# Clearing the causal mask in the probabilities on GpSimd instead of adding it on TensorE

### What is the reference?

```python
def _L0_attn_ref(x, W_qkv, W_out):
    qkv = jnp.einsum('btc,fc->btf', x, W_qkv)
    ...
    att = jnp.einsum('bhqd,bhkd->bhqk', q, k) / jnp.sqrt(jnp.float32(D))
    causal = jnp.tril(jnp.ones((T, T), dtype=bool))
    att = jnp.where(causal[None, None], att, -jnp.inf)
    att = jax.nn.softmax(att, axis=-1)
    out = jnp.einsum('bhqk,bhkd->bhqd', att, v)
    out = out.transpose(0, 2, 1, 3).reshape(B, T, C)
    return jnp.einsum('btc,oc->bto', out, W_out)
```

### Which lines change?

In turns 0 to 6 the eight diagonal steps have no mask product. When both halves of a step's exponentials are there, GpSimd sets the part above the diagonal to zero, in the first 128 queries of all four heads, in one instruction. The values product and the addition of such a step wait for that instruction. The last turn keeps its mask products.

```diff
+    DIAGONAL = [j * P >= c * C for c, j, q0, nq in STEPS]
+    CLEARED = [sum(DIAGONAL[:s + 1]) for s in range(NS)]
+    def cleared_by_pool(i):
+        return i < TURNS - 1
+    def wait_probs(eng, i, s):
+        if DIAGONAL[s] and cleared_by_pool(i):
+            eng.wait_ge(probs_cleared, i * CLEARED[-1] + CLEARED[s])
+        else:
+            eng.wait_ge(probs_made, i * 2 * NS + 2 * s + 2)
...
     def add_probs(eng, i, s):
-        eng.wait_ge(probs_made, i * 2 * NS + 2 * s + 2)
+        wait_probs(eng, i, s)
...
+        def clear_probs(i, s):
+            block = probs[:, PROBS_SLOT[s], :, 0:P]
+            pool.wait_ge(probs_made, i * 2 * NS + 2 * s + 2)
+            pool.affine_select(out=block, in_=block, compare_op=ALU.is_ge, fill=0.0, base=0,
+                               pattern=[[0, GH], [1, P]], channel_multiplier=-1).then_inc(probs_cleared, 1)
...
         def attend_slot(i, s, slot):
             if (s, slot) == ATTN_AT:
                 normalise(i, 0)
+            if s < NS and slot == 2 and DIAGONAL[s] and cleared_by_pool(i):
+                clear_probs(i, s)
             if s < NS and slot == 2 and STEPS[s][1] > 0 and not added_by_vector(i):
                 add_probs(pool, i, s)
...
         def values(i, s):
-            pe.wait_ge(probs_made, i * 2 * NS + 2 * s + 2)
+            wait_probs(pe, i, s)
...
-                diagonal = j * P >= c * C
+                diagonal = DIAGONAL[s] and not cleared_by_pool(i)
                 mm = pe.matmul(scoresT[hp][:, h2, 0:nq], k_stack[u][0:3 * HD + 2, h, j * P:(j + 1) * P],
                                q_stack[u][0:3 * HD + 2, h, q0:q0 + nq], start=True, stop=not diagonal)
                 if diagonal:
                     mm = pe.matmul(scoresT[hp][:, h2, 0:P], identb[:, :], mask_queries[:, :],
                                    start=False, stop=True)
```

More of the change, by code:

```diff
@@ L221, in attend @@
     probs_made = sem("probs_made")
+    probs_cleared = sem("probs_cleared")
     values_made = sem("values_made")
```

### What did one profiled run look like?

How to read it: one execution, slowest core, us unless ns; L and a number is a source line. 1 busy time by engine, 2 the same in 40 slices (tenths; PEclk the granted TensorE clock), 3 DMA queues, 4 the chain that set the end, 5 groups by cost and what they waited for, 6 DMA issues and landing times. The chain is left out here.

```text
span 931.4 us, 11724 instructions
## 1 busy us (share of the span) xinstructions
PE 768.7 (83%) x4182; PEld 447.5 (48%) x4197; DVE 657.1 (71%) x971; ACT 436.2 (47%) x607; POOL 472.9 (51%) x356
## 2 busy tenths in 40 slices
PE   4879988889799599899799799988647998889764
PEld 1444656456356356546556456554213554445431
DVE  5734755865785884784784684684827999999993
ACT  1212106516534743643733543645415767776752
POOL 6745014575494394493494393590102365556532
PEclk9985679899799799899899899898878999999996
DMA  7464306317225413513514414361011112210000
GB/s 218 138 157 153 122 19 157 122 45 170 90 69 131 131 55 82 168 43 89 162 43 98 130 55 123 90 224 59 12 56 46 44 48 69 68 47 23 12 30 27
DMA packets 51505, 84.46 MB, mean 91 GB/s; under 512 B 20813, under 2 KB 29799, under 8 KB 50295
## 3 DMA queue, kind: packets, MB, share of 16 engines
q1 hardware_dynamic: 28727, 52.77, 18.9%
q0 software_dynamic: 6624, 18.49, 7.8%
q10 hardware_dynamic: 16096, 12.45, 4.6%
HBM read 36.48 MB, written 21.77 MB: 63 GB/s over the span
## 5 line engine op out<-in xcount | busy, mean ns | idle before, releaser
L400 POOL TENSOR_TENSOR attn_probs<-attn_probs 128x2048 f32<-128x2048 f32 (+3 forms) x70 | 231.6, 3309 | 117.9 <-ACT attn_probs L966 97.7
L1097 DVE TENSOR_REDUCE attn_part_max<-attn_work 128x1 f32<-128x512 f32 (+3 forms) x384 | 192.3, 546 | 49.3 <-PE attn_work L723 30.8
L966 ACT ACTIVATE attn_probs<-attn_scoresT 128x1024 f32<-128x1024 f32 (+1 forms) x192 | 151.5, 809 | 122.4 <-PE attn_scoresT L807 69.5
L723 PE MATMUL attn_work<-attn_k_stack,attn_q_stack 96*128 96x512 f32 (+3 forms) x384 | 145.7, 443 | 21.7 <-DVE attn_part_max L1097 12.0
L698 PE MATMUL attn_work<-xT,attn_w 128*128 128x512 f32 x576 | 148.4, 408 | 8.3 <-DVE attn_qk L1067 8.3
L804 PE MATMUL attn_scoresT<-attn_q_stack,attn_k_stack 98*128 98x512 f32 (+3 forms) x384 | 129.1, 413 | 11.1 <-ACT attn_probs L966 6.5
L698 PEld LDWEIGHTS attn_work<-xT,attn_w 128*128 128x128 f32 x576 | 107.7, 193 | 39.8 <-DVE attn_qk L1067 10.2
L723 PEld LDWEIGHTS attn_work<-attn_k_stack,attn_q_stack 96*128 96x128 f32 x384 | 77.9, 212 | 81.5 <-issue 31.9
L1467 PE MATMUL feed_gu<-xT,feed_xT 128*128 128x352 bf16 x512 | 84.1, 319 | 25.0 <-DVE feed_gu_sb L1369 25.0
L804 PEld LDWEIGHTS attn_scoresT<-attn_q_stack,attn_k_stack 98*128 98x128 f32 x384 | 75.6, 207 | 31.7 <-ACT attn_probs L966 14.6
L1067 DVE TENSOR_TENSOR attn_qk<-attn_work,attn_qk 128x512 fp32r<-128x512 f32 x32 | 22.1, 691 | 96.5 <-ACT attn_qk L870 96.5
(11 more groups left out here) (120 smaller groups left out, 1162.4 us busy)
## 6 DMA issues: line engine op xcount, KB each, us to landing
attn_q_stack<-attn_qk SPq DMA_DIRECT2D x96, 128.0 KB
attn_k_stack<-attn_qk POOLq DMA_DIRECT2D x64, 128.0 KB, 4.7
w_scratch<-attn_w SPq DMA_DIRECT2D x4, 1536.0 KB, 6.2
attn_w<-w_scratch SPq DMA_DIRECT2D x4, 1536.0 KB, 8.3
h_scratch<-attn_probs SPq DMA_DIRECT2D x16, 256.0 KB, 2.3
attn_k_stack<-attn_qk SPq DMA_DIRECT2D x32, 128.0 KB, 4.1
attnT_scratch<-attn_out_copy SPq DMA_DIRECT2D x16, 256.0 KB, 2.4
out_dram<-feed_y SPq DMA_DIRECT2D x16, 256.0 KB, 2.0
```

What stands on the lines that cost most here:

```text
L400: eng.tensor_tensor(sums_at(s), sums_at(s), probs[:, PROBS_SLOT[s], :, 0:nq], ALU.add).then_inc(probs_added, 1)
L723: mm = pe.matmul(bank[:, 0:nk], q_stack[u][0:3 * HD, h, t * P:(t + 1) * P], k_stack[u][0:3 * HD, h, k0:k0 + nk], start=True, stop=not diag ...
L966: act.activation(probs[:, PROBS_SLOT[s], hp * 2:hp * 2 + 2, 0:nq], scoresT[hp][:, :, 0:nq], ACT.Exp, scale=SM_SCALE).then_inc(probs_made, 1)
L1097: dve.tensor_reduce(part_max[:, k0 // C, h, t:t + 1], work[u][:, 0:nk], AX_X, ALU.max, negate=True).then_inc(work_free[u], 1)
```

### How fast was the old version?

| | |
|---|---|
| median of 3 runs | 935.14 us (933.4 to 936.82) |
| profiled execution | 933.17 us, span 931.4 us |
| TensorE busy | 768.7 us (83%) |
| VectorE busy | 657.1 us (71%) |
| GpSimd busy | 472.9 us (51%) |
| ScalarE busy | 436.2 us (47%) |
| GpSimd additions (L400) | 70, 231.6 us, mean 3309 ns |
| mask products of the transposed scores (L807) | 256, 59.0 us, mean 236 ns |

### Did it help?

Change in run time: +3.2%.

The changed kernel takes 965.1 us (median of 4 runs, 961.78 to 966.58) against 935.26 us: a ratio of 1.0315, 95% interval 1.0281 to 1.0349. It is slower by about 30 us, five times the forecast loss.

The account below looks back on a forecast made before the run. TensorE, in program order at 83% busy, was taken to bound the attention turns, GpSimd close behind in each second half. About 1.1 us a turn made +8 us over seven turns, taken as +6: 941 us against 935.26, range 928 to 953.

Parts of the forecast that it names:

- How late the last values product would start: End of a turn: last values product waits for normalisation, four clears and three steps' additions, until 424.5 us instead of about 421.6.
- That a mask product costs 0.11 us, and its removal so saves 3.5 us a turn: TensorE, diagonal steps: 32 mask products a turn removed at 0.11 us each, 3.5 us saved, half in the first four steps.
- the 1.7 us by which the gapless stretch was to begin earlier: Masks saved in a turn's first half start GpSimd's gapless last four steps about 1.7 us earlier, ending near 422.8 us.
- the forecast growth of 1.1 us a turn: Each turn's end: the turn grows by about 1.1 us, TensorE idle where saved masks would have paid; seven turns +8 us.
- That a clear behind the other turn's normalisation can cost something in the first half: First half of a turn: a clear queued behind the other turn's normalisation can cost something more; no size given.
- That some turns lose less, for which the forecast took 6 us in place of 8: Turns in which GpSimd has gaps lose less than 1.1 us, so +6 us was taken, not +8.
- The argument for a gain: Clear nearer 0.4 us, slack backlog: two thirds of 3.5 us a turn stay, 919 us, or half, 927; faster: chance 0.28.

### Why was the prediction wrong?

The prediction was 941 us, slower, with a range of 928 to 953 us; the kernel takes 965.1 us. The direction and the place were right. Two terms of the sum were not: the saving by the removed mask products was put too high, and the clock that TensorE is granted behind its waits was left out.

**The main cause.** In the changed kernel GpSimd has no gap in the last four diagonal steps of a turn. Its clear of the last step comes in program order behind a normalisation, three other clears and the additions of three steps, and the turn's last values product, with the next turn's projection behind it in TensorE's order, waits for it. With the mask product kept in that last step alone the kernel took 939.6 us (ratio to before 1.005 in place of 1.0315), so this one clear a turn carries 24.8 of about 30 us. 12.6 us of that are waits of TensorE for the clear (28.2 us in the changed kernel, 15.6 us without that clear), and 10.6 us are the projections, whose products average 425 ns in place of 403 ns; in the traced stretch behind such a wait the granted clock was 0.50, which is 1.2 GHz, where the kernel before had 1.00. With mask products kept in all of the last four steps the kernel took 934.1 us, the same as before.

**How late the last values product would start: right.** The prediction had it wait for one normalisation, four clears of 0.7 us and the additions, so that it starts 28.5 us after the turn's first wide addition; in the traced fifth turn it starts 28.3 us after it. The clear was estimated at 0.7 us from one of 128 columns (0.287 us) and took 0.63 us, 0.78 us with its place in the row. The Trainium skill, GPSIMD Engine Reference, section "Elementwise — side-by-side cycle accounting", gives 1.03 cycles an element where the ports bind and about 2.6 for a two-input operation; from 128 to 512 columns this trace has 0.34 us for 384 elements, 0.9 ns or 1.1 of its 1.2 GHz cycles an element, and agrees. That this was the price of a clear, and not that of an addition (1.27 us at the same width), the estimate had right.

**That a mask product costs 0.11 us, and its removal so saves 3.5 us a turn: wrong, and the first step to fail.** The distance between starts was read beside score tiles of 512 queries, and the price was multiplied by the count without asking what TensorE waits for next. With the mask products taken out and nothing put in (so that nothing masks), the kernel took 928.98 us, 6 us less over seven turns: 0.9 us a turn. Beside score tiles of 256 queries a mask was worth 0.10 us, as reckoned; beside those of 128 queries, where 3.69 us became 3.68, nothing. In the first two thirds of a traced turn nearly twenty masks gave 0.2 us together. TensorE waits there for other engines: the table of waits of the kernel before has 15.0 us at the transposes of the values for ScalarE, and 12.0 us for VectorE's row maxima. With the masks out, the wait at those transposes grew from 4.54 to 5.59 us in the fifth turn, and from 15.0 to 17.6 us in all: what was saved ahead of a wait came back as a longer wait. So the 1.7 us by which the gapless stretch was to begin earlier did not come; in the fifth turn of the changed kernel it begins 0.9 us later. Without the 1.7 us the forecast growth of 1.1 us a turn becomes 2.8, or 20 us in seven turns, and the sum 955 us.

**The clock was left out.** The prediction counted a wait at its own length. In the changed kernel the projection behind the last values product takes 4.4 to 5.5 us in each of the first six turns, 3.04 to 3.06 us before the change: between 1.3 and 2.5 us a turn, 10.7 us over the six. With it the sum of 955 us becomes 966 us, where 965.1 was measured. That the two meet so closely is in part luck: the waits before the last product are 0.4 to 2.4 us, 12.5 us in seven turns, where the sum has 20 us for them. And of the five turns between marks at the same place of every turn, four are 5.7 to 6.5 us longer than before and one is 1.0 us shorter. Why that one is shorter was not looked into. That standing still brings the slow projection about was shown by filling the wait: with 36 unused matmuls put before that product (2.18 us where TensorE had waited 2.44 us in the fifth turn), the same projection took 3.04 to 3.06 us in all six turns. In the kernel before, waits of 1.0 to 1.2 us put there left it at 3.06 us, and one of 2.5 us made it 4.35 us. The Trainium skill, TensorE: Matmul & The Clock Gate, section "What's actually happening", says that "the default state is throttled, and activity releases the throttle"; its section "HAM oscillation — how this bites in real kernels" describes kernels that pay for the slow level again behind each gap. The trace agrees as far as each of these six turns pays at its end, 1.3 to 2.5 us; but not behind every wait, as the kernel before has one of 2.21 us with 3.05 us behind it. Filling the gap did not bring the kernel's time back, though (962.3 us, not told apart from 965.1 us): in the first three turns the filler took 4.02, 3.02 and 3.67 us in the place of waits of 0.41, 1.15 and 2.44 us. How much of the 30 us the clock would give back if it were held up everywhere stays open.

**GpSimd's occupancy was no cost to speak of.** With three quarters of the clears' load on GpSimd, but on a tile that nobody waits for and with no mask products, the kernel took 932.06 us, 3 us above the kernel with neither masks nor clears (928.98 us) and not slower than before. So GpSimd's later additions did not hold up the slots of the probabilities by more than that.

**That a clear behind the other turn's normalisation can cost something in the first half: true, and small.** Two such waits in step 3 made 7.7 us; with only the first four steps cleared the kernel was no slower than before. What paid for them was not taken apart.

**That some turns lose less, for which the forecast took 6 us in place of 8: not to that effect.** The sixth turn is 1.0 us shorter than before. But the second, whose wait before the last product is only 1.15 us, has waits of 1.46 and 2.24 us before the values products of two earlier steps, and is 6.5 us longer than before, as much as the fifth (6.2 us).

**The argument for a gain** supposed a clear of 0.4 us and a backlog with slack, and so 919 or 927 us. A clear takes 0.63 us, and even with neither masks nor clears the kernel did not get below 926.9 us in any run.

### What carries over to other kernels?

Before work is moved to a less busy engine, look at the last step of the stretch and not at the engine's share: GpSimd was busy 51% of the span, but at the end of each turn it had a queue, and whatever is put behind that queue and ahead of TensorE costs the queue. The saving of a removed product is the time its stretch gets shorter, so read what ends the idle time of the engine there before multiplying a price by a count. Keep the old way where the new one has no slack (here the last step, or the last four), and do not price a wait of TensorE at its length alone: look at the granted clock, or at the time of the same products, behind it. Here that came to 10.6 us beside 12.6 us of waiting.

### What did the runs show of the hardware that was not expected?

- In the changed kernel twelve products took 4.52 us at 444.39 us, behind a wait of 2.02 us, where a full-clock projection takes 3.06 us. With the wait alone put into the kernel before, it stayed at 3.06 us behind 1.04 to 1.23 us. The length of the last wait does not sort the cases, though: 2.21 us in the kernel before was followed by 3.05 us; with clears in the first four steps only, 1.80 us was followed by 4.59 us in one turn and 2.22 us by 3.05 us in the next; and in the first two turns of the changed kernel 0.41 and 1.15 us, with other waits shortly before them, were followed by 4.50 and 4.54 us.
- With the mask products taken from TensorE and no clear to wait for, its granted clock was lower: 0.901 in the median of seven runs, against 0.909 in that of 22 runs of the kernel before, with the two overlapping (0.886 to 0.903, and 0.887 to 0.916). Its waits for ScalarE had grown.
- GpSimd's select of 512 f32 columns in four blocks took 0.63 us, half of its two-input addition of the same width (1.27 us), and up to 1.62 us at its slowest. What slowed those few was not looked into.
